# Two transformer layers with gated cross attention: weighted sums of the second attention in one stretch, rows of maxima behind them, outputs turned two slots sooner

## The diff under test

`weighted` now issues all 16 products of a unit in one run, in slot 1 (VALUE_SLOT) of step u + 3, and `max_rows` follows it directly, in slot 1 also in step 8. `out_rows(s - 3)` stands in slot 3 of the same step, where before it was `out_rows(s - 4)` in slot 1 of the next: two slots sooner. The ring's order changes with it: the outputs' item stands behind raw(3, 1) and no longer behind the maxima. ScalarE copies the weighted sums in slot 2, in front of that slot's exponential. The loops end two steps sooner (UNITS + 3), with nothing in the steps left out. The number of instructions is the same on every engine.

```diff
@@ TensorE
-            def weighted(u, kc):
+            def weighted(u):
 
                 b, g = divmod(u, NG)
-                if kc == 0:
-                    pe.wait_ge(S["probs1_sb"], (u + 1) * GH)
-                    if u >= 1:
-                        pe.wait_ge(S["outT1_sb"], u)
-                    else:
-                        pe.wait_ge(S["qpack_sb"], 1)
-                for j in range(GH):
-                    ins = mm(bank[32 * j:32 * j + 32, 6, 0:SQ], va1[:, b * KC + kc, g * GH + j, :],
-                             probs1[:, (u % 2) * GH + j, kc, :], start=kc == 0, stop=kc == KC - 1)
-                if kc == KC - 1:
-                    ins.then_inc(S["pv1_ps"], 1)
+                pe.wait_ge(S["probs1_sb"], (u + 1) * GH)
+                if u >= 1:
+                    pe.wait_ge(S["outT1_sb"], u)
+                else:
+                    pe.wait_ge(S["qpack_sb"], 1)
+                for kc in range(KC):
+                    for j in range(GH):
+                        ins = mm(bank[32 * j:32 * j + 32, 6, 0:SQ], va1[:, b * KC + kc, g * GH + j, :],
+                                 probs1[:, (u % 2) * GH + j, kc, :], start=kc == 0, stop=kc == KC - 1)
+                ins.then_inc(S["pv1_ps"], 1)
...
-            for s in range(UNITS + 5):
+            for s in range(UNITS + 3):
...
-                    if j == max_slot(s) and 0 <= s - 1 < UNITS:
+                    if j == VALUE_SLOT and 0 <= s - 3 < UNITS:
+                        weighted(s - 3)
+                    if j == MAX_SLOT and 0 <= s - 1 < UNITS:
                         max_rows(s - 1)
-                    if j == OUT_SLOT and 0 <= s - 4 < UNITS:
-                        out_rows(s - 4)
+                    if j == OUT_SLOT and 0 <= s - 3 < UNITS:
+                        out_rows(s - 3)
...
-                    u, turn = divmod(s * GH + j - VALUE_LAG, GH)
-                    if 0 <= u < UNITS:
-                        for kc in ((), (0, 1), (2,), (3,))[turn]:
-                            weighted(u, kc)
-
@@ ScalarE
-                    u, turn = divmod(s * GH + j - VALUE_LAG, GH)
-                    if turn == 0 and 0 <= u - 1 < UNITS:
-                        u = u - 1
+                    if j == VALUE_SLOT + 1 and 0 <= s - 3 < UNITS:
+                        u = s - 3
                         act.wait_ge(S["pv1_ps"], u + 1)
...
-                    if j == max_slot(s) and 0 <= s - 1 < UNITS:
+                    if j == MAX_SLOT and 0 <= s - 1 < UNITS:
@@ the slots
 SCORE_LAG = 2 * GH - 1
-VALUE_LAG = 3 * GH - 1
-OUT_SLOT = 1
+VALUE_SLOT, MAX_SLOT, OUT_SLOT = 1, 1, 3
```

More of the change, by code:

```diff
@@ L1472 @@
 SCORE_LAG = 2 * GH - 1
-VALUE_LAG = 3 * GH - 1
-OUT_SLOT = 1
-def max_slot(s):
-    return 1 if s < UNITS else 0
+VALUE_SLOT, MAX_SLOT, OUT_SLOT = 1, 1, 3
 def ring_items():
     items = []
-    for s in range(UNITS + 5):
+    for s in range(UNITS + 3):
         for j in range(GH):
@@ L1488, in ring_items @@
                 items += [("score", s, j, 0), ("score", s, j, 1)]
-            if j == max_slot(s) and 0 <= s - 1 < UNITS:
+            if j == MAX_SLOT and 0 <= s - 1 < UNITS:
                 items.append(("max", s - 1))
-            if j == OUT_SLOT and 0 <= s - 4 < UNITS:
-                items.append(("out", s - 4))
+            if j == OUT_SLOT and 0 <= s - 3 < UNITS:
+                items.append(("out", s - 3))
     return items
```

## What the kernel has to compute

```python
q = _split_heads(Q @ W_Q + b_Q)
k = _split_heads(K @ W_K + b_K)
v = _split_heads(V @ W_V + b_V)
scores = jnp.einsum('bhqd,bhkd->bhqk', q, k) * inv_sqrt_dk
weights = jax.nn.softmax(scores, axis=-1)
out = jnp.einsum('bhqk,bhkd->bhqd', weights, v)
...
x = x + jnp.tanh(g_xattn[1]) * _L1_xattn_ref(_layernorm(x, axis=-1), ctx_1024, ctx_1024, L1_xattn_W_Q, L1_xattn_b_Q, L1_xattn_W_K, L1_xattn_b_K, L1_xattn_W_V, L1_xattn_b_V, L1_xattn_W_O, L1_xattn_b_O)
x = x + jnp.tanh(g_ffn[1]) * _L1_ffn_ref(_layernorm(x, axis=-1), L1_ffn_router_w, L1_ffn_gate_up_proj, L1_ffn_down_proj, L1_ffn_shared_gate_w, L1_ffn_shared_up_w, L1_ffn_shared_down_w)
```

## The kernel as it stood

| | us |
|---|---|
| median of 3 runs | 179.2 |
| lowest, highest run | 177.21, 182.09 |
| profiled execution, span | 177.0 |
| TensorE busy in it | 154.0 (87%) |
| VectorE busy | 107.0 (60%) |
| ScalarE busy | 85.1 (48%) |
| GpSimd busy | 64.1 (36%) |
| mean granted TensorE clock | 0.981 |

### Its profile

One profiled execution on the slowest core, in us unless ns is written; L12 is line 12 of the kernel. 1 busy time (PEld: TensorE's weight loads), 2 busy tenths in 40 slices (PEclk: granted clock), 3 DMA queues, 4 the chain that ended last, 5 costly groups with the idle time before them and its releaser, 6 DMA issues.

```text
span 177.0 us, 3316 instructions
## 1 busy us (share of the span) xinstructions
PE 154.0 (87%) x1241; PEld 104.8 (59%) x1246; DVE 107.0 (60%) x296; ACT 85.1 (48%) x144; POOL 64.1 (36%) x95
## 2 busy tenths in 40 slices
PE   0499996699999988998997999998986888999994
PEld 0255892673589985763443445444543664599994
DVE  0549848798734367799987889885331568402032
ACT  2124536362046204757975877878961066601110
POOL 6479934786493712199900000000020446000000
PEclk9999999659999999999999999999999999999999
DMA  5999920005587692001440000000004200000002
GB/s 148 390 327 426 400 85 2 0 2 133 134 178 152 135 341 122 0 20 28 74 61 4 0 0 4 0 0 4 0 0 122 119 2 2 0 4 0 4 1 62
DMA packets 4294, 15.42 MB, mean 87 GB/s; under 512 B 949, under 2 KB 1845, under 8 KB 3493
## 3 DMA queue, kind: packets, MB, share of 16 engines
q1 hardware_dynamic: 2980, 11.66, 21.3%
q10 hardware_dynamic: 576, 2.44, 3.9%
q0 software_dynamic: 720, 1.09, 3.0%
HBM read 13.94 MB, written 1.25 MB: 86 GB/s over the span
## 4 chain that ended last, share of the span: by engine, by line
PE 62%; DVE 15%; POOL 9%; DMA 5%; issue 4%; ACT 3%; POOLq 0%; ACTq 0%; DVEq 0%
PE bank L483 55%; PE bank L487 5%; DMA fc1T_sb<-q_rows 3%; POOL fc1T_sb L462 2%; POOL q_rows L457 2%; DVE top L1262 2%; DVE k L1264 2%; DMA x_sb<-in_x 2%; DVE stats L1174 2%; POOL rstd L372 1%; ACT arena L1132 1%; POOL xb L391 1%; DVE normed L1179 1%; DVE meanvar L1175 1%; DVE res_b L1230 1%
## 5 line engine op out<-in xcount | busy, mean ns | idle before, releaser
L1380 DVE TENSOR_REDUCE mx<-bank 128x1 f32<-128x512 f32 x64 | 41.9, 687 | 6.5 <-PE bank L483 6.1
L1096 ACT ACTIVATE arena<-bank 128x1024 f32<-128x1024 f32 x32 | 32.1, 1025 | 9.5 <-PE bank L483 8.9
L368 POOL TENSOR_SCALAR rstd<-meanvar 128x2 f32<-128x2 f32 x10 | 2.2, 223 | 62.0 <-DVE meanvar L1175 62.0
L483 PE MATMUL bank<-kpack,fc1T_sb 72*128 72x512 bf16 x64 | 22.7, 383 | 1.7 <-DMA fc1T_sb<-q_rows 1.0
L483 PE MATMUL bank<-fc1T_sb,kpack 104*128 104x256 bf16 x128 | 19.3, 272 | 0.1
L483 PE MATMUL bank<-arena,va 128*32 128x256 f32 x256 | 18.6, 387 | 0.5 <-ACT outT L1090 0.5
L483 PEld LDWEIGHTS bank<-fc1T_sb,kpack 104*128 104x128 bf16 x128 | 12.0, 97 | 6.2 <-issue 1.6
L483 PEld LDWEIGHTS bank<-kpack,fc1T_sb 72*128 72x128 bf16 x64 | 6.1, 97 | 12.2 <-issue 5.4
L487 PE MATMUL bank<-const_sb,normed 128*128 128x128 f32 x16 | 4.3, 339 | 8.9 <-DVE normed L1179 8.9
L483 PEld LDWEIGHTS bank<-arena,va 128*32 128x32 f32 x256 | 6.2, 108 | 6.8 <-issue 4.3
L487 PEld LDWEIGHTS bank<-const_sb,normed 128*128 128x128 f32 x16 | 2.3, 156 | 12.9 <-issue 7.4
(11 more groups left out here) (231 smaller groups left out, 298.9 us busy)
## 6 DMA issues: line engine op xcount, KB each, us to landing
kpack<-k_parts SPq DMA_DIRECT2D x3, 768.0 KB
fc1T_sb<-in_fc1T SPq DMA_DIRECT2D x1, 2048.0 KB, 12.2
fc_sb<-in_fc SPq DMA_DIRECT2D x1, 2048.0 KB, 16.4
fc_sb<-in_gateup ACTq DMA_DIRECT2D x2, 1024.0 KB, 7.3
arena<-in_down SPq DMA_DIRECT2D x1, 1024.0 KB, 4.7
k_parts<-arena SPq DMA_DIRECT2D x8, 96.0 KB, 2.2
fc1T_sb<-q_rows POOLq DMA_DIRECT2D x9, 64.0 KB, 3.0
ctxT_sb<-in_ctxT SPq DMA_DIRECT2D x2, 256.0 KB, 5.0
```

The source lines that it names most:

```text
L368: pool.tensor_scalar(rstd[:, k, i:i + 2].unsqueeze(2), meanvar[:, k, i:i + 2, 1:2], EPS, None, ALU.add)\
L483: return pe.matmul(o, lhsT, rhs, start=start, stop=stop, **k)
L1096: act.activation(probs1[:, n % (2 * GH), :, :], bank[:, 2 + 2 * (n % 2):4 + 2 * (n % 2), :], ACT.Exp, scale=SCALE)\
L1380: dve.tensor_reduce(mx1[:, b * 2 + qt, g * GH + j:g * GH + j + 1], bank[:, r, :], AX_X, ALU.max)\
```

## Measured

The edit saved 0.85% of the run time.

The changed kernel takes 176.84 us (median of 11 runs, 176.5 to 177.49); the kernel before took 178.85 us (11 runs, 177.21 to 182.99). The ratio is 0.9915, with a 95% interval of 0.9893 to 0.9937: about 1.5 us less, inside the two per cent that were named as the bound. It is smaller than the 2.0 us between the medians because it leaves out the slower state of the chip, in which some runs of the kernel before fell (182.09 and 182.99 us). The forecast was 177.2. The profiled execution spans 175.4 us (forecast 175.5) and took 177.19 us as a run, so some 1.8 us lie around a span.

A forecast was written before the change was run, and what follows sets the result against it. TensorE bounds the old loop; VectorE and three banks bound the new one. Gains of 1.10 (head) and 0.44 (tail) sum to 1.5 us, span 177.0 to 175.5; time 177.2, placed between 175.7 and 177.7, range 174.8 to 179.8.

The forecast's parts named there:

- TensorE bounds the old step: Old attention loop: runs at TensorE's pace, TensorE being busy 6.71 of the 6.72 us of a step.
- raw21's wait for the broadcast: Old step: raw21, slot 2's raw score for half 1, waits for ScalarE's broadcast of the maxima; no price given.
- if TensorE alone decided, a step would gain 0.96: New step: TensorE's sum is 5.76 us against 6.72; the forecast said this gain would not be reached.
- A way in of 0.09 and a way out of 0.15 for each narrow stretch, none between weighted sums and maxima: TensorE's matmuls with 32 stationary columns or fewer: some 0.24 us per stretch, no drain before the maxima products.
- VectorE's loop, not TensorE's sum, sets the new step: New step: loop through VectorE and three banks takes 6.48 us, against TensorE's sum of 5.76.
- r30, r31, reciprocal each +0.63: VectorE in the new loop: slot 3's two reductions and the reciprocal follow each other by 0.63 us.
- products done +0.46: VectorE in the new loop: 0.46 us from reciprocal to finished product, ahead of reduction r00 of the next step.
- its two ways in: New loop up to raw11: by r00's bank at 4.25 us, or by raw10 and scores at 4.23.
- The wait of raw30 for the broadcast is covered: Slot 3's first raw score: waits 0.27 us for the maxima's bank, covered by VectorE's queue with 0.14 to spare.
- The tail follows ScalarE, gain 0.44: From raw20 of step 7 to the last turned outputs: TensorE waits for ScalarE's exponentials, 16.17 us against 16.61.
- Rival B: Attention loop: TensorE's sum decides, step of 5.85 us, 1.9 us more gain, span 173.6; chance 0.14.
- It stands at the fastest of the three runs: Basis for span to time: profiled execution of the kernel before placed at the fastest run, 177.21 us; median 179.2.

The follow-up runs named there:

- halved reductions: VectorE's reductions of the raw scores read half of the keys: steps of 6.72 us in the kernel before, 6.14 us in the changed kernel.
- the breaks: Changed kernel with a full-width product of 16 columns between the four kc rounds of each unit's weighted sums: steps of 7.11 and 7.12 us.
- the two stretches: Changed kernel with weighted sums split, kc 0 and 1 with maxima in slot 1, kc 2 and 3 in slot 2: steps 6.28 us, ratios 0.9849 and 0.9818.

## Afterwards

### Why the prediction was right

- *TensorE bounds the old step.* Right only in part: halved reductions leave it at 6.72, so it isn't VectorE's, but it was TensorE's and ScalarE's loop over the broadcast, with some 6.5 of TensorE's own work. The forecast took the 6.71 busy us for work, and noted raw21's wait for the broadcast without a price. It did no harm, because the forecast subtracts the new loop from the measured 6.72; but "if TensorE alone decided, a step would gain 0.96" counts 0.2 of waiting as switches of shape. Three switches of 0.24 are the 0.7 from 6.5 to 5.81.
- *A way in of 0.09 and a way out of 0.15 for each narrow stretch, none between weighted sums and maxima.* Their sum is borne out by the breaks (0.25 each with their small product) and by the two stretches (6.04 for 5.81); the way in is seen again as 0.31 for 0.22 (107.73 to 108.04), the way out as 0.13 (0.57 for 0.44 with the breaks). That there is none in front of the maxima fits the 0.21 from the first maxima product to the next raw score; the stretch is 1.98 (1.93 forecast).
- *VectorE's loop, not TensorE's sum, sets the new step.* Shown: 6.14 with halved reductions. The size was off by 0.12 (6.36 for 6.48), in two terms: "r30, r31, reciprocal each +0.63" measured 2.46 from r20 to the reciprocal (104.09 to 106.55) against 0.66 + 3 x 0.63 = 2.55, and "products done +0.46" measured 0.38 to the start of r00 (106.93), which begins 0.09 before the product's recorded end. raw11 followed r00 by 0.80 instead of 0.83, and the stretch gave 0.05 back. (The forecast's own terms, 3.43 + 0.83 + 0.31 + 1.93, make 6.50; the 6.48 rounds between its two ways in.) Three such steps are worth 0.36 and step 4 took 0.10 more up to its raw20 (3.88 for 3.78), which makes the 0.26 by which the head gained more.
- *The wait of raw30 for the broadcast is covered.* Shown: without it the step stays at 6.36. Its size was right too: 0.27 forecast, 0.29 by TensorE's starts (0.73 for 0.44).
- *The tail follows ScalarE, gain 0.44.* Measured 0.47. The scores of slot 1 in step 8 wait for an exponential as laid out, and the last maxima moved alone are worth 0.55, so the rest of the change seems to add nothing in the tail.
- *Rival B* named the bound behind VectorE wrongly: it is not TensorE's 5.85 (5.76 by the forecast's own sum) but ScalarE's 6.14, so B's 173.6 us of span could not have come about even with VectorE's loop gone. The prediction checks ScalarE for raw30's wait, the copies and the tail; its loop through the maxima, `scores -> stretch -> maxima -> broadcast`, is nowhere added up.
- *"It stands at the fastest of the three runs"* was the wrong basis: the changed kernel's profiled run took 1.8 us more than its span, and 177.0 + 1.8 is 178.8, near the median of before over 11 runs (178.85); two later runs of the kernel before with spans of 177.0 took 178.78 and 178.87. By that the sum gives 175.5 + 1.8 = 177.3; placing it between the two bases came to nearly the same by chance.
- The span agreed to 0.1 us partly by two errors outside the change (0.39 and -0.62) that offset each other and a step that gained 0.12 more than forecast.

### What to carry to other kernels

Add up the work of every engine, and beside it every loop that goes through two engines and their shared buffers: with work of 5.8 us on TensorE and 5.65 on VectorE (both sums from rows) the step was 6.36, because the long piece on TensorE starved VectorE for 0.90 us as soon as it outlasted what three banks hold. An engine that is shown busy all the time can stand in such a loop too, as TensorE did in the old step. Packing products of one tile shape together saves a fixed price at each change of shape, but the best packing is not the longest run: half as long, with one change of shape more, was shorter here. To find out whether a named wait costs anything, remove it: one listed with 0.50 us cost nothing, while the loop that would bound next held none of the scores in the changed kernel's list of weight loads.

### What was not expected of the hardware

Behind the loop the changed kernel ran part of its time at a lower granted clock, which the profile of before did not. Table of windows, changed kernel and then the kernel before, at the same distance from the last turned outputs:

```profile
135.50:140.00 4.50, 4.50 (x17) 3.64 (x16) 1.84 (x7) 0.21 (x1) 1.85 (x4) 0.65 0.15 62
```

```profile
137.72:142.22 4.50, 3.49 (x21) 2.78 (x19) 1.84 (x7) 0.37 (x1) 1.85 (x4) 1.00 0.14 60
```

A mean of 0.65 is a mixture of the two levels, 1.2 and 2.4 GHz, mostly the lower. In the same 4.50 us TensorE got through 17 matmuls, busy throughout, where before it did 21 in 3.49 busy us. The twelve products of the shared experts that begin shortly in front of the window are recorded with 4.44 us (from 135.04) instead of 2.76 (from 137.26); an idle piece of 0.85 behind them took up part of that, and the program came out of it 0.62 us late.

TensorE had been shown busy for 36.5 of the 39.1 us of the loop, and 39.0 of 40.9 in the kernel before, but between the last turned outputs and the window it was busy for only 1.89 of 2.97 us, in both kernels alike. So what it did in front doesn't tell the two apart. In the profiles of the changed kernel taken again and of the outputs as before, the clock fell as well, but only some 8.7 us behind the last turned outputs.

It doesn't belong to the change. From the last turned outputs to the end of the span it is 42.25 us in the kernel before, in one profile of the two-stretch kernel (174.3 - 132.05) and, within 0.05, in the changed kernel with the maxima off the ring (175.6 - 133.30), and in these the clock stays up. It is 42.8 where it falls: in the other profile of two stretches (172.8 - 130.00), in the changed kernel again (175.0 - 132.23) and in the kernel before with only its last maxima moved (177.0 - 134.17). Of the eleven runs of the changed kernel seven show a mean clock of 0.971 (spans 174.9 to 175.7) and four 0.98 or 0.981 (174.7 to 175.0); the mean alone doesn't tell, since the profile of two stretches with this fall reads 0.98 too. What decides in which runs it falls stays open. A loss of this size is as large as the effects measured here, and is seen only by comparing the windows behind the change.
